# Three small scatters of GpSimd, taken out of a group and placed one by one between other work

## What was changed

The order in GpSimd's stream changes, and nothing else. `find` now issues one scatter (j) at a time. Before, the three followed the three row scatters directly. After, the first comes behind `second`, the second inside `front`, between the root of the token variance and the wait for the mean and variance, and the third behind `front`, ahead of `image_low`. For the last image all three still come ahead of the row scatters, as before.

```diff
-            def front(i):
+            def front(i, found=None):
 
                 gp.wait_ge(d_tvar, i + 1)
                 nc.gpsimd.tensor_tensor(trstd[:, :, 0], tvar[:, :, 0], neghalf[0:HT, 0:2], ALU.pow).then_inc(g_trstd, 1)
 
+                if found is not None:
+                    find(found, 1)
                 gp.wait_ge(d_mv, i + 1)
                 nc.gpsimd.tensor_tensor(ve1[:, :], MV[:, :, 1], epsc[:, :], ALU.add).then_inc(g_e1, 1)
...
-            def find(a):
-                for j in range(3):
-                    gp.indirect_dma_start(PXS[:, :], bass.IndirectOffsetOnAxis(ap=SLI[0:ROWS[j], j:j + 1], axis=0),
-                                          FT[0:ROWS[j], j, :], None, bounds_check=DUMMY - 1,
-                                          oob_is_err=False).then_inc(s_find, 16)
+            def find(a, j):
+                gp.indirect_dma_start(PXS[:, :], bass.IndirectOffsetOnAxis(ap=SLI[0:ROWS[j], j:j + 1], axis=0),
+                                      FT[0:ROWS[j], j, :], None, bounds_check=DUMMY - 1,
+                                      oob_is_err=False).then_inc(s_find, 16)
 
             def scatter(a, last_one=False):
 
                 gp.wait_ge(d_row, a + 1)
                 hold()
                 if last_one:
-                    find(a)
+                    for j in range(3):
+                        find(a, j)
                 for j in range(3):
                     gp.indirect_dma_start(XS[:, :], bass.IndirectOffsetOnAxis(ap=SLI[0:ROWS[j], j:j + 1], axis=0),
                                           ROW[0:ROWS[j], j, :], None, bounds_check=DUMMY - 1,
                                           oob_is_err=False).then_inc(s_scat, 16)
-                if not last_one:
-                    find(a)
...
                     scatter(i - 2, last_one)
                 if back:
                     second(i - 1)
+                if do_route and not last_one:
+                    find(i - 2, 0)
                 if more:
-                    front(i + 1)
+                    front(i + 1, i - 2 if do_route else None)
+                elif do_route and not last_one:
+                    find(i - 2, 1)
+                if do_route and not last_one:
+                    find(i - 2, 2)
                 if more2:
                     image_low(i + 2)
```

## What the kernel has to compute

```python
h = tok(x)                                    # 196 tokens an image
h = concatenate([h, txt], axis=1)             # 324 tokens an image
h = h + attn(layernorm(h))                    # 12 heads, window 64
xf = layernorm(h).reshape(-1, D)              # N = 10368 tokens
probs = softmax(xf @ switch_w + switch_b)
prob_max, routes = max(probs), argmax(probs)
sort_idx = lexsort((-prob_max, routes))       # by expert, the most probable first
keep = rank < capacity                        # rank within the expert
y = where(keep, expert[routes](xf), xf)
h = h + y * prob_max
```

## The kernel as it stood

| | |
|---|---|
| median of 3 runs | 1438.87 us (1436.68 to 1441.73) |
| the profiled execution's own time | 1448.23 us |
| its span | 1446.4 us |
| PE busy | 1317.0 us (91%) |
| DVE busy | 1022.5 us (71%) |
| ACT busy | 707.7 us (49%) |
| POOL (GpSimd) busy | 623.1 us (43%), 838 instructions |
| L619 POOL, rows to `dispatched` | x96, mean 1037 ns |
| L608 POOL, pairs to `found` | x96, mean 998 ns |
| granted TensorE clock, 60 to 950 us | 0.96 |

### One profiled run, no edit

The page is one execution under the profiler, slowest core; times in us unless marked ns, Lnnn a source line. Parts: engine busy times, 40 slices in busy tenths (PEclk is TensorE's granted clock), DMA queues, the critical chain, the costliest instruction groups (busy, mean ns, idle before and its releaser), DMA issues. The chain is left out here.

```text
span 1446.4 us, 47134 instructions
## 1 busy us (share of the span) xinstructions
PE 1317.0 (91%) x15562; PEld 1185.8 (82%) x15563; DVE 1022.5 (71%) x3422; ACT 707.7 (49%) x1306; POOL 623.1 (43%) x838
## 2 busy tenths in 40 slices
PE   5699999999999999999999999601999999999996
PEld 4688888888888888888888888501999999999996
DVE  6367777687777577677777777466577777777775
ACT  0356656556656556565655755350344443443442
POOL 6215444354454354444454454366233333333332
PEclk9699999899999899899999999855899999999998
DMA  7222322222222222223222221670111111111110
GB/s 170 78 54 52 72 65 50 62 63 53 69 68 47 65 56 60 55 64 64 51 68 63 67 67 28 145 196 0 30 44 40 44 45 39 43 42 38 41 45 26
DMA packets 70862, 87.72 MB, mean 61 GB/s; under 512 B 15098, under 2 KB 60676, under 8 KB 70833
## 3 DMA queue, kind: packets, MB, share of 16 engines
q1 hardware_dynamic: 58882, 70.72, 20.3%
q0 software_dynamic: 11952, 16.65, 3.9%
HBM read 52.47 MB, written 18.81 MB: 49 GB/s over the span
## 5 line engine op out<-in xcount | busy, mean ns | idle before, releaser
L586 POOL TENSOR_TENSOR gpause<-neghalf 128x1 f32<-128x1 f32 x120 | 22.9, 191 | 400.4 <-DVE OT L1678 224.4
L1416 DVE TENSOR_REDUCE MX<-ST 108x4 f32<-108x468 f32 x288 | 167.3, 635 | 16.8 <-PE ST L978 13.3
L714 ACT ACTIVATE PR<-ST 117x1296 f32<-117x1296 f32 x96 | 120.2, 1252 | 119.6 <-PE ST L1011 119.6
L1025 PE MATMUL Y<-V,PR 117*54 117x17 f32 x4608 | 139.9, 207 | 5.4 <-DMA V<-VT 4.9
L1025 PEld LDWEIGHTS Y<-V,PR 117*54 117x54 f32 x4608 | 130.3, 136 | 17.5 <-DMA V<-VT 6.0
L878 ACT CAST HTH<-TX 128x384 fp32r<-128x384 f32 x176 | 75.7, 482 | 134.6 <-PE TX L1219 134.6
L912 PE MATMUL G<-WEH,imgH 121*108 121x194 f32 x512 | 139.8, 273 | 0.3 <-DVE WP L1351 0.3
L912 PE MATMUL G<-WEH,imgL 121*108 121x194 f32 x512 | 133.4, 260 | 0.0
L912 PE MATMUL G<-WEL,imgH 121*108 121x194 f32 x512 | 133.3, 260 | 0.0
L866 ACT ACTIVATE HS<-HX 128x768 f32<-128x768 f32 x89 | 72.3, 812 | 114.2 <-PE HX L1208 114.2
L631 POOL TENSOR_TENSOR imgL<-img,imgH 121x1568 fp32r<-121x1568 f32 x32 | 114.0, 3564 | 30.2 <-DVE XN L1393 29.5
(11 more groups left out here) (273 smaller groups left out, 3543.9 us busy)
## 6 DMA issues: line engine op xcount, KB each, us to landing
img<-in_x SPq DMA_DIRECT2D x32, 741.1 KB
scratch<-dispatched SPq DMA_DIRECT2D x92, 102.0 KB, 1.9
V<-VT SPq DMA_DIRECT2D x32, 258.2 KB
W<-in_w SPq DMA_DIRECT2D x4, 1152.0 KB
W<-in_w SPq DMA_DIRECT2D x8, 576.0 KB, 10.1
V<-VT SPq DMA_DIRECT2D x32, 129.1 KB
WS<-in_wtok SPq DMA_DIRECT2D x5, 726.0 KB
V<-VT SPq DMA_DIRECT2D x32, 100.4 KB
```

The source lines that it names most:

```text
L714: nc.scalar.activation(PR[:, j % 2, :, :, :, :, :].rearrange("p m o g s q -> p m (o g s q)"), ST[0:KW, :, 0:8 * QB], ACT.Exp).then_inc(a_e ...
L1025: last = mm(Y[64 * s:64 * s + QB, (HD + 1) * h:(HD + 1) * (h + 1)], PR[:, j % 2, h % HG // 2, s, h // HG, h % 2, :], V[:, 2 * j + s, (HD + ...
L1416: v.tensor_reduce(M[:, u, :, r, :], ST[0:2 * QB, r, 0:4 * KW].rearrange("p (t g k) -> p t g k", t=2, g=2), AX_X, ALU.max, negate=True).the ...
```

## Forecast, written ahead of the run

TensorE was taken to bound the stretch, at about 26.4 us an image. About 0.08 us times 31, or +2.5 us, less 1 or 2 us from V waits, gave about +1 us on 1438.9 us: 1440 us, between 1434 and 1446 us.

## Timing with the edit

New time over old: 1.0065, so slower.

| | before | after |
|---|---|---|
| median of 5 runs | 1436.68 us (1433.05 to 1441.73) | 1447.66 us (1445.96 to 1453.16) |
| profiled execution, own time | 1448.23 us | 1453.16 us |
| its span | 1446.4 us | 1451.4 us |
| DVE busy | 1022.5 us | 1047.0 us |
| POOL busy | 623.1 us | 637.4 us |

The changed kernel is slower: the ratio is 1.0065 (95% interval 1.0035 to 1.0095), which is 9 us; the medians lie 11 us apart. Both profiled executions were long ones for their kernel, 11.6 us above the median before and 5.5 us above it after, so the two spans show only 5 us of it, and the traces have to be read turn by turn. A turn is the time from the `gpause` that opens an image's scatters to the next one.

A forecast was written before the change was run, and what follows sets the result against it.

The forecast's parts named there:

- Nobody waits for the pair scatters: GpSimd's six back-to-back scatters: nobody waits for the three pair scatters, so taking them out of the group alone shortens nothing.
- The first scatter delays the token root: Behind the power: reciprocal root 0.4 to 0.5 us later, XN slack 0.4 us, 0 to 0.15 us an image reaches TensorE.
- The second fits into the 2.27 us wait: GpSimd's wait for the mean and variance: the second scatter, needing about 1.7 us, fits into these 2.27 us.
- The third scatter: One scatter goes into each later gap, about 1.7 us behind arithmetic; no separate term is given for the third.
- Fewer scatters behind the V transfers: Shared DMA engines: TensorE lost 4.9 us in six V waits; fewer scatters may give back 1 or 2 us.
- The slower rival: Token root's delay passes wholly to TensorE, 0.3 us an image, for 1448 us; slower by over 0.3% had chance 0.28.

## Afterwards

### Why the prediction was wrong, and what the runs showed

**The main cause.** The third pair scatter, put ahead of GpSimd's low-half subtraction `imgL`, makes that 3.55 us instruction start 0.8 us later. VectorE's first routing operation (LG, 24 elements a partition) reads two SBUF tensors while `imgL` reads SBUF, and is held until `imgL` ends: it took 1.47 us instead of 0.59 us. The one-hot matrix (OHb) that TensorE wants next came 0.88 us later; TensorE had about 0.4 us to spare and waited 0.49 us for it in each turn. The turn of an image grew from 26.25 to 26.96 us. Of these 0.71 us the third scatter makes 0.62 us, since the turn is 26.34 us with it put back, and the first two make 0.09 us. That is near 20 us an execution. The last turn loses 7 us more in another way, and rarer pauses of TensorE for transfers give back part of the sum, so that 9 us are left; both are told below.

These kernels show it (medians of each trace; XN are the normalised tokens, VectorE's last result before `imgL` may start):

| kernel | `imgL` ends after XN's start | LG | turn |
|---|---|---|---|
| changed, `imgL` of half the size (the other half is left out) | 3.78 us | 0.17 us | 26.35 us |
| before | 4.67 us | 0.59 us | 26.25 us |
| changed, third scatter back in the group | 4.67 us | 0.66 us | 26.34 us |
| before, with 1.77 us of idle arithmetic ahead of `imgL` | 5.43 us | 1.35 us | 26.75 us |
| before, third scatter alone moved | 5.47 us | 1.41 us | 26.81 us |
| changed | 5.47 us | 1.47 us | 26.96 us |
| changed, `imgL` in four instructions | 5.88 us | 1.88 us | 27.37 us |

In the first row `imgL` ends before LG starts, and LG takes its free time. In all others LG ends 0.04 to 0.05 us after `imgL`, whether a scatter, arithmetic or a longer `imgL` moves it, and past the kernel before's value the turn follows LG. With the third scatter back in the group the kernel took 1436.01 us, the same as before within the interval (ratio 0.9988 to 1.0050); with the third scatter alone moved, the ratio to the kernel before was 1.0070; with `imgL` halved, the changed kernel was even faster than the kernel before, ratio 0.9950.

The Trainium skill, page SBUF — State Buffer, section Who interferes with whom, says that a VectorE operation with two SBUF inputs contends with a GpSimd instruction that reads SBUF, and that an operation with one SBUF input contends in the 2-port modes. By that rule LG had to wait for `imgL`, and the trace agrees (1.47 us, ending 0.06 us after `imgL`). XAL, a VectorE operation that reads PSUM and SBUF, ran under `imgL` in both kernels and was not held in either: 0.49 us before, 0.50 us after, which agrees too. With LG written as three products of one SBUF tensor and a scalar, the first of them was held for 1.47 us; whether it ran in such a mode, no run shows. Shown by the runs is that LG ends when `imgL` does; that it is the reads of SBUF that hold it is this rule, as no run moved LG's inputs elsewhere.

**Step by step, what the prediction had said.** It gave 1440 us, between 1434 and 1446 us, with no change as the likeliest outcome.

- *Nobody waits for the pair scatters, and taking them out of the group shortens nothing by itself.* Right for the turns in the loop: GpSimd only waited longer for the second statistics, 6.15 us instead of 2.08 us. Wrong for the last turn of the image part, where VectorE now waits 7.23 us for them (told below).
- *The first scatter delays the token root by 0.4 to 0.5 us, of which 0 to 0.15 us a turn reach TensorE.* The delay was mis-sized. A scatter behind the power starts 0.24 us after it, not 0.68 us, which was read from a scatter behind another operation. VectorE's idle time ahead of the operation that takes the token root grew only from 0.23 to 0.34 us. The forecast effect, 0.08 us a turn, came out (with only the first two scatters in the gaps the turn was 26.34 us against 26.25 us), but from a delay several times too large, so that is partly luck.
- *The second fits into the 2.27 us wait for the mean and variance.* Right: 0.86 us of that wait were left.
- *The third scatter.* This is the step that failed, and it failed by being left out: the sum priced two scatters of three. The trace of before held all that was needed. GpSimd ended its last operation of `front` at 524.35 us and started `imgL` at 525.31 us. It had 0.95 us to itself there, and a scatter behind arithmetic wants 1.7 us (1.69 us in the trace after), so `imgL` had to start about 0.8 us late. And LG, with 0.59 us for what takes 0.18 us elsewhere, ended within 0.04 us of `imgL`: the hold was already there. The third scatter cost 27 turns of 0.62 us, near 17 us; with the first two it is near 20 us.
- *Fewer scatters behind the V transfers give back 1 or 2 us, at most the 4.9 us of the waits.* Mis-sized, by much: the waits were priced by their own length, and not by the lower clock that follows some of them. This is what hides half of the damage, and it is told next.
- *The slower rival: the delay of the token root passes to TensorE wholly, for 1448 us.* The time measured, 1447.66 us, lies near it, but by another road: that delay cost 0.09 us a turn and not 0.3 us.

**Where 20 us became 9.** In the profiled execution before, three turns took 33.00, 33.67 and 33.28 us instead of 26.25 us, 21.2 us too many in all. In each TensorE had been kept waiting by a transfer: 1.05 and 1.72 us for V (the values of the attention), and 0.32 us for V with 1.26 us for the row of maxima MM. The busy time in six-microsecond stretches of one of them (columns: busy us of PE, PEld, DVE, ACT, POOL, each with its instructions; granted clock; DMA share; GB/s):

```profile
483.00:489.00 6.00, 4.28 (x74) 3.64 (x70) 2.83 (x17) 2.45 (x3) 1.78 (x3) 1.00 0.48 72
489.00:495.00 6.00, 6.00 (x99) 5.00 (x96) 2.73 (x12) 2.63 (x3) 3.58 (x4) 0.52 0.00 0
495.00:501.00 6.00, 6.00 (x86) 5.66 (x85) 2.25 (x7) 3.12 (x8) 1.16 (x1) 0.50 0.05 7
501.00:507.00 6.00, 6.00 (x55) 5.30 (x54) 3.29 (x22) 4.91 (x15) 0.08 (x1) 0.85 0.46 119
```

And the row of TensorE that ended the pause, in the same turn:

```profile
488.68 2.02 PE L1025 MATMUL Y<-V,PR 117*54 117x17 f32 x48 [1.72 <-DMA V<-VT]
```

After the pause of 1.72 us the clock was granted at half (1.2 GHz) until the stretch from 501 us on, and a wait of 1.7 us cost 7.4 us. In the changed kernel no wait of TensorE for V or MM was recorded between 60 and 955 us, no turn was over 27.5 us, and the granted clock was 1.00 from 130 to 880 us against 0.97. So the change gives back such turns, and loses 0.71 us in all the others. In the two profiled executions the 27 turns in between took 728.5 us after and 732.3 us before: 19.8 us more by the longer turns, 23.6 us less by the disturbed ones. The last turn took 7.0 us more (told next) and the rest of the span 1.8 us, which together are the 5 us between the two spans.

How many disturbed turns an execution without a profile has is not shown. As an estimate: a loss of 19.8 and 7.0 us and a net of 9 to 11 us leave 16 to 18 us given back, some two turns of 7 us. One kernel tests the sum: in the kernel before with the idle arithmetic added no scatter moves, its trace keeps two turns of 33 us, and its last turn is not longer. Its turns are 0.50 us longer, 13.5 us in 27, and it took 14.0 us more than the kernel before, 1448.30 against 1434.34 us. With nothing given back the hold is paid in full.

The three scatters in the group go with these turns: 4.9 us of waits for V in the kernel before and 2.8 us, with two turns of 33 us, in the kernel before with the idle arithmetic added, which has them all in the group; at most one wait of 0.3 us in each kernel that has a scatter or more taken out of the group. That the scatters' packets hold V up is argued from that and from the order of the transfers, not shown: no run changed the traffic alone.

**The last turn.** When the last images are routed, VectorE can compute the second statistics only after the row scatters have landed, for which it waits over 11 us before and after the change alike. Before, the pair scatters were issued ahead of that wait of GpSimd for the statistics; now they stand behind it. Before (GpSimd, then VectorE):

```profile
940.50 0.98 POOL L608 DMA_INDIRECT found<-FT,SLI  x1 [0.30 <-issue]
946.84 0.20 POOL L602 TENSOR_TENSOR ve<-ROW,epsc 128x3 f32<-128x3 f32 x1 [5.35 <-DVE ROW L1456]
```

```profile
950.13 0.15 DVE L1498 RECIPROCAL FT<-ES 128x3 f32<-128x3 f32 x1
```

After:

```profile
943.55 0.19 POOL L604 TENSOR_TENSOR ve<-ROW,epsc 128x3 f32<-128x3 f32 x1 [9.16 <-DVE ROW L1462]
...
947.59 0.98 POOL L609 DMA_INDIRECT found<-FT,SLI  x1 [0.30 <-issue]
```

```profile
954.16 0.18 DVE L1504 RECIPROCAL FT<-ES 128x3 f32<-128x3 f32 x1 [7.23 <-DMA found<-FT,SLI]
```

The reciprocal that writes the next pairs (FT) may start only when the pair scatters have landed, and the last of them was issued until 948.57 us. The turn took 26.0 us instead of 19.0 us. All traces divide the same way. With all three pair scatters ahead of the statistics there is no such wait: 19.0 us in the kernel before, 18.4 us with the idle arithmetic added. With one or more behind them there is one: 5.0 us with the third alone moved, 6.2 us with the third back in the group, 7.2 us in the changed kernel, 7.0 us with `imgL` in four instructions, 7.1 us with half of it, 6.6 us with LG as three products, and turns of 23.7 to 26.0 us. So the change costs these 5 to 7 us once an execution, apart from the hold.

**What stays open.** How the transfers for V come to be late, and how often, as said above. And with the third scatter alone moved the turn grew by 0.56 us, while TensorE's recorded wait for OHb is 0.45 us a turn; where the other 0.1 us lies was not followed.

### What to carry to other kernels

A gap in one engine's timeline is free only as far as what stands behind it: before putting work into a gap, measure the gap against the work (0.95 us against 1.69 us here), and ask which instruction is pushed and what overlaps it on other engines. An operation that is far longer than its equals and ends with an instruction of another engine (0.59 us for 24 elements where the next takes 0.18 us) is a hold that the profile counts as busy; it will grow one for one when the other instruction moves. Where a kernel sits on TensorE's full clock, count pauses of TensorE by what the clock does after them, not by their length. And read the last turns of a pipeline apart from its loop: gaps that were nearly free in the loop led to a wait of 7 us there.

### What the runs showed of the hardware that was not expected

- The hold of VectorE by GpSimd did not end between two of GpSimd's instructions. With `imgL` cut into four instructions back to back, LG came 2.13 us after the first had begun, when the third was running (each takes about 1 us), and it waited through the fourth, for 1.87 us in all.
- It was not limited to operations with two SBUF tensors: a product of one SBUF tensor of 8 elements with a scalar of each partition took up to 1.47 us instead of 0.22 us.
- GpSimd starts an indirect DMA 0.24 us after a power, 0.61 us after a product, mostly 0.64 to 0.68 us after the addition `gpause`, and 0.30 us after another indirect DMA.
- A pause of TensorE of 1.72 us, for one late transfer, was followed by half the clock, and its turn was 7.4 us longer, more than four times its length. The length of the pause did not decide it alone: a pause of 0.89 us in the kernel before left the clock at 1.00 (a turn of 27.13 us), and one of 0.83 us in the kernel with the idle arithmetic was followed by 0.50 (33.05 us).
